# Decoder layer on eight cores: the last attention group reordered, eleven weight rows read back into buffers of their own, gathers spread out, idle products moved

### What does this kernel compute?

```python
def reference(x, ctx, ...):
    x = x + attn(layernorm(x), ...)        # 32 heads, 8 kv groups, rope, causal, plus 32 latent heads
    x = x + cross(layernorm(x), ctx, ...)  # 8 heads of 64, along the 64-token axis, below
    x = x + ffn(layernorm(x), ...)
    return x

def attn(x):
    q, k, v, lv = x @ w_q, x @ w_k, x @ w_v, x @ w_lv
    lk = (x @ w_lq) @ w_lk
    q, k, lk = rope(q), rope(k), rope(lk)
    return causal(q, k, v) @ w_o + causal(q, lk, lv) @ w_lo

def cross(q, k):                            # per sequence, channels = 64
    qh, kh, vh = Wq q, Wk k, Wv k
    qh = softmax(qh, over head channels) * SCALE; kh = softmax(kh, over positions)
    out = Wo ((kh @ vh^T)^T-product with qh) + bo
    return out / norm(out) * g * sqrt(64)

def ffn(x):                                 # 512 -> 1376 -> 512
    A, g = quant_act(x, ri_in, 128)         # 8-bit blocks of 16, last 128 channels twice
    Wg, Wu = quant_w(w_gate, ri_in), quant_w(w_up, ri_in)   # 4-bit blocks of 16, columns reordered
    h = silu(A @ Wg.T * g) * (A @ Wu.T * g)
    Am, gm = quant_act(h, ri_mid, 128)
    return Am @ quant_w(w_down, ri_mid).T * gm
```

### Which lines change?

SCHEDULE has its turns earlier, and its last part is one entry shorter. In the last group the transposes of the probabilities and the weighted values come earlier, and one output product less stands before them. Eleven rows of the last 22 are gathered to buffers that are no longer used then (five slots of `halves`, `qT`, `keys`, `pT`, and parts of `aT`), three before; the gathers, which were issued several at a time at the start, are issued singly between other work. Only 3 late backs stand ahead of the cross attention; three stand inside it, the others between the links of the two normalizations and behind them. Two tiles' softmax parts go from ScalarE to VectorE. Idle products are added before the first turn and before the cross attention and removed inside it. Two of three passes of the second part of the down product are moved ahead of the last turn of the hidden tile.

```diff
-SCHEDULE = "tttt tttdtd tbtbdtd tbtbtdt tbtdtt tbtdtdb dbddbdbbb"
+SCHEDULE = "tttt tttttd tbdttbd tbdttbt ttdttbd tbdtdbd bdddbbbb"
-TAIL = 2
-LATE = 8
+TAIL = 1
+LATE = 6
...
-EXTRA = 3
+EXTRA = FT
...
-    return mem.ring16[:, slot] if slot < RING else mem.halves[:, slot - RING]
+    return mem.ring16[:, slot] if slot < RING else mem.extra[slot - RING]
...
+FIRST_FILLS = {(1, 1): 2, (1, 2): 3, (2, 5): 4, (3, 1): 5, (3, 2): 6, (3, 5): 7}
+UP_GATHERS = {(1, 4): 0, (1, 5): 1, (2, 0): 2, (2, 1): 3}
+UP = 2 * FT
+LAST_FILLS = {1: [UP + 5], 2: [UP + 6], 3: [UP], 4: [UP + 7], 5: [UP + 1], 6: [UP + 2]}
+CROSS_FILLS = {1: UP - 2, 3: UP - 1}
...
+def freed_extra(i):
+
+    if i < HALF_SLOTS:
+        return "back", back_number(max(u for u in range(len(UNITS)) if u % HALF_SLOTS == extra_half(i)))
+    return (("S_full", KVH), ("S_full", KVH), ("AV_full", KVH), *[("o_done", 2 * KVH)] * 3)[i - HALF_SLOTS]
...
-            gather_rows(1)
             add_rope(2, 0)
             pool.wait_ge(s["eT_full"], KT)
-            for q in range(0, KT):
-                fill_ring(q)
+            fill_ring(0)
             add_rope(2, 1)
-            for q in range(KT, 2 * KT):
-                fill_ring(q)
+            fill_ring(1)
             add_rope(2, 2)
-            for q in range(2 * KT, RING):
-                fill_ring(q)
...
+            pe.wait_ge(s["idle_rdy"], 1)
+            keep_busy(7, TB0_row)
             pe.wait_ge(s["const_ld"], 16)
             pe.wait_ge(s["xn_rdy"], 1)
             turn_tokens(1, TB0, M.xn).then_inc(s["xT_full"], 1)
...
             out_projection(g - 1, 0, range(2, GROUP))
-            out_projection(g - 1, 1, range(0, 2))
             uses(g, 1)
             turn_probabilities(g)
+            out_projection(g - 1, 1, range(0, 2))
+            weighted_values(g)
+            uses(g, 2)
             out_projection(g - 1, 1, range(2, GROUP))
-            uses(g, 2)
             uses(g, 3)
-            weighted_values(g)
+            out_projection(g, 0, range(0, 2))
             uses(g, 4)
+            out_projection(g, 0, range(2, GROUP))
             uses(g, 5)
-            out_projection(g, 0, range(0, 2))
+            out_projection(g, 1, [0])
             uses(g, 6)
-            out_projection(g, 0, range(2, GROUP))
-            late(-2, -1)
-            out_projection(g, 1, [0])
-            late(-1, 0)
             turn_columns(1)
             out_projection(g, 1, [1])
+            late(-1, 0)
+            out_projection(g, 1, [2])
+            spread_maxima(1)
             late(0, 1)
-            out_projection(g, 1, [2])
-            late(1, 2)
-            spread_maxima(1)
             out_projection(g, 1, [3])
+            late(1, 3)
...
-            for v in range(2, LATE):
-                late(v, v + 1)
-                keep_busy(1, TB0_row)
+            keep_busy(5, TB0_row)
             pe.wait_ge(s["cq_ld"], 32)
             pe.wait_ge(s["xn_rdy"], 2)
             for t in range(4):
                 cross_project(t)
-            pe.wait_ge(s["u_out"], backs_before(MID + LATE))
+            pe.wait_ge(s["u_out"], backs_before(MID + 3))
+            keep_busy(8, filler(MID + 2))
             for t in range(CROSS):
                 cross_turn(t)
                 if t + 4 < CROSS:
                     cross_project(t + 4)
-                keep_busy(3, UB0_row)
+                if t in CROSS_BACKS:
+                    v = 3 + CROSS_BACKS.index(t)
+                    late(v, v + 1)
+                    pe.wait_ge(s["u_out"], backs_before(MID + v))
+                    keep_busy(1, filler(MID + v))
+                else:
+                    keep_busy(2, filler(MID + 2 + len([x for x in CROSS_BACKS if x < t])))
...
-            late(LATE, LATE + 2)
+            late(LATE, LATE + 1)
...
-            keep_busy(4, M.O[:, :])
+            late(LATE + 1, LATE + 3)
+            keep_busy(1, M.O[:, :])
...
-            keep_busy(7, M.O[:, :])
+            late(LATE + 3, LATE + 4)
+            keep_busy(5, M.O[:, :])
...
-            keep_busy(3, M.O[:, :])
+            late(LATE + 4, LATE + 5)
+            keep_busy(1, M.O[:, :])
...
                 project(M.PJ[h][:, cols], M.xT, M.onehot[:, :, cols], s["xp_full"])
-            for v in range(LATE + 2, NU_ROWS):
+                late(LATE + 6 - h, LATE + 7 - h)
+            for v in range(LATE + 7, NU_ROWS):
                 late(v, v + 1)
                 keep_busy(2, M.O[:, :])
...
             turn_hidden(1)
-            keep_busy(11, M.S[:, :])
+            down(1, range(2))
+            keep_busy(4, M.S[:, :])
             turn_hidden(2)
-            down(1)
+            down(1, range(2, 3))
             down(2).then_inc(s["yd_full"], 1)
...
+CROSS_BACKS = [3, 5, 6]
+
+
 def on_act(t):
 
-    return t in (1, 3, 5)
+    return t == 1
```

More of the change, by code:

```diff
@@ L196, in ring_slot @@
     first = 2 * FT
-    return q % RING if q < first else RING + q - first if q < first + EXTRA else (q - EXTRA) % RING
+    return q % RING if q < first else RING + q - first
 def ring_before(q):
@@ L244, in fills @@
     at = [[] for _ in USES]
-    left = list(range(RING, len(RING_ITEMS)))
+    left = list(range(RING, 2 * FT - 3))
     for v in range(MID):
@@ L248, in fills @@
             at[v].append(left.pop(0))
-    assert len(left) >= FT
-    return at, left
-FILLS, FILLS_LATE = fills()
+    assert not left
+    return at
+FILLS = fills()
+FIRST_FILLS = {(1, 1): 2, (1, 2): 3, (2, 5): 4, (3, 1): 5, (3, 2): 6, (3, 5): 7}
[3 more added lines that the diff above has]
+CROSS_FILLS = {1: UP - 2, 3: UP - 1}
 def backs_before(v):
@@ L267, in last_down_back, with extra_half @@
     return max(back_number(u) for u in range(len(UNITS)) if UNITS[u][0] == "down")
+def freed_extra(i):
+    if i < HALF_SLOTS:
+        return "back", back_number(max(u for u in range(len(UNITS)) if u % HALF_SLOTS == extra_half(i)))
+    return (("S_full", KVH), ("S_full", KVH), ("AV_full", KVH), *[("o_done", 2 * KVH)] * 3)[i - HALF_SLOTS]
+def extra_half(i):
+    return (len(UNITS) + i) % HALF_SLOTS
 def rope_columns(r):
@@ L340, in __init__ @@
         self.top, self.flag = few(2), few(1, I32)[0:1, :]
-        self.spare = few(1)
+        self.spare = few(4)
         self.gsc = few(10)
@@ L363, in __init__, with pair @@
         self.vals = sb("vals", [P, 2, (1 + GROUP) * HD])
+        def pair(room):
+            return room.bitcast(F16).rearrange("p (a n) -> p a n", a=2)
         self.s_sb = sb("s_sb", [P, HK, SEQ])
@@ L382, in __init__ @@
         self.halves = sb("halves", [P, HALF_SLOTS, 2, DM], F16)
+        a = self.aT[:, :, :, :].rearrange("p g a n -> p (g a n)")
+        self.extra = [self.halves[:, extra_half(i)] for i in range(HALF_SLOTS)] + \
+            [pair(self.qT[:, :, :].rearrange("p a n -> p (a n)")), pair(self.keys[:, 0:GROUP, :].rearrange("p a n -> p (a n)")),
+             pair(self.pT[:, :, :].rearrange("p a n -> p (a n)"))] + [pair(a[:, i * DM:(i + 1) * DM]) for i in range(3)]
         self.eT = [self.unit[:, 0:KT, :], d[:, 2:2 + KT, :]]
@@ L436 @@
 SEMAPHORES = (
-    "const_ld x_ld ctx_ld lq_ld cw_ld cq_ld ri_ld idx_ld first_q first_kv first_lk first_lv w_ld0 w_ld1 wo_ld0 wo_ld1 wo_ld2 "
+    "const_ld x_ld ctx_ld lq_ld cw_ld cq_ld ri_ld idx_ld first_q first_q2 first_kv first_lk first_lv w_ld0 w_ld1 wo_ld0 wo_ld1 wo_ld2 "
     "dve_own pool_own var_rdy root_rdy xn_rdy xT_full xT_rdy lq_full lq_rdy "
@@ L444 @@
     "ring_ld0 ring_ld1 ring_ld2 ring_ld3 ring_ld4 ring_ld5 ring_ld6 ring_ld7 ring_ld8 ring_ld9 ring_ld10 "
+    "ring_ld11 ring_ld12 ring_ld13 ring_ld14 ring_ld15 ring_ld16 ring_ld17 ring_ld18 "
     "idle_rdy bits16 x3_rdy onehot_rdy cq_full qs_rd cq_exp cq_rec cq_norm cq_norm_last cqT_full cqT_rdy y_full sq_rdy ss_full nrm_rdy inv_rdy inv_full red_in red_row red_most red_out "
@@ L504, in _ @@
             c = GROUP * HD
-            for name, cols in (("first_q", slice(0, c)), ("first_kv", slice(c, c + 2 * HD)), ("first_lk", None),
+            for name, cols in (("first_q", slice(0, c // 2)), ("first_q2", slice(c // 2, c)), ("first_kv", slice(c, c + 2 * HD)), ("first_lk", None),
                                ("first_lv", slice(c + 2 * HD, QKV))):
@@ L555, in gather @@
                                                in_offset=bass.IndirectOffsetOnAxis(ap=idx, axis=0))
+            nc.gpsimd.memset(M.idle[:, :], 0.0).then_inc(s["idle_rdy"], 1)
             if sweep is not None:
@@ L570, in _ @@
             nc.gpsimd.memset(M.spare[:, :], 0.0)
-            nc.gpsimd.memset(M.idle[:, :], 0.0).then_inc(s["idle_rdy"], 1)
             pool.wait_ge(s["const_ld"], 16)
@@ L575, in _, with gather_rows @@
             nc.gpsimd.tensor_copy(M.identh[:, :], ident).then_inc(s["bits16"], 1)
-            def gather_rows(m):
-                for k in range(KT):
+            def gather_rows(m, ks=range(KT)):
+                for k in ks:
                     gather(M.wraw[:, m, k, :], D["w_gu"][m], M.idx_in[:, k:k + 1]).then_inc(wg_ld[m], 16)
@@ L609, in fill_ring @@
```

(67 more changed lines are left out.)

### Where does the old version spend its time?

How to read it: one execution, slowest core, us unless ns; L and a number is a source line. 1 busy time by engine, 2 the same in 40 slices (tenths; PEclk the granted TensorE clock), 3 DMA queues, 4 the chain that set the end, 5 groups by cost and what they waited for, 6 DMA issues and landing times. The chain is left out here.

```text
span 334.3 us, 5509 instructions; the slowest of 8 cores (323.9 to 334.3 us)
## 1 busy us (share of the span) xinstructions
PE 299.6 (90%) x2079; PEld 191.7 (57%) x2079; DVE 204.4 (61%) x427; ACT 152.3 (46%) x288; POOL 160.9 (48%) x165
## 2 busy tenths in 40 slices
PE   1799999979969899999998999969759999999973
PEld 0766758645755675775774774544423466654431
DVE  2066657519699577877777677551446424937882
ACT  1106252214546537538457257465786553781110
POOL 3033361563657645866747447676527483211310
PEclk9999999979989999999999999996995699999999
DMA  7999999999964982995995450742523202100001
GB/s 167 317 333 283 310 331 334 314 333 320 334 228 141 298 314 91 319 333 156 271 358 192 157 186 36 217 185 63 160 86 69 75 17 63 25 2 1 0 2 40
DMA packets 14802, 62.36 MB, mean 187 GB/s; under 512 B 1872, under 2 KB 3040, under 8 KB 11824
## 3 DMA queue, kind: packets, MB, share of 16 engines
q1 hardware_dynamic: 7888, 42.19, 39.0%
q0 software_dynamic: 3776, 14.11, 14.0%
q10 hardware_dynamic: 3104, 5.64, 4.4%
HBM read 56.03 MB, written 5.90 MB: 185 GB/s over the span
## 5 line engine op out<-in xcount | busy, mean ns | idle before, releaser
L1406 PE MATMUL O<-wo,aT 128*128 128x512 f32 x128 | 64.8, 631 | 1.8 <-ACT aT L720 1.8
L604 POOL TENSOR_TENSOR halves<-unit,halves 128x512 f16<-128x512 f32 (+2 forms) x34 | 38.4, 1128 | 14.6 <-ACT halves L720 14.5
L596 POOL TENSOR_TENSOR unit<-unit,w_scale 128x512 f32<-128x512 f32 (+1 forms) x22 | 23.3, 1058 | 39.0 <-ACT unit L756 38.9
L754 ACT ACTIVATE unit<-unit 128x512 f32<-128x512 f32 (+2 forms) x34 | 20.8, 610 | 44.2 <-DVE unit L964 42.7
L1406 PEld LDWEIGHTS O<-wo,aT 128*128 128x128 f32 x128 | 23.3, 202 | 19.9 <-issue 17.8
L1359 PE MATMUL PJ<-xT,qkv_room 128*128 128x128 f32 x256 | 33.3, 288 | 0.9 <-DMA qkv_room<-w_qkv 0.9
L1359 PEld LDWEIGHTS PJ<-xT,qkv_room 128*128 128x128 f32 x256 | 31.5, 202 | 2.8 <-issue 1.6
L720 ACT ACTIVATE halves<-unit 128x512 f16<-128x512 f32 (+2 forms) x34 | 20.9, 614 | 26.3 <-POOL unit L596 26.3
L1396 PE MATMUL PJ<-qkv_room,xT 128*128 128x512 f32 x64 | 31.1, 619 | 0.0
L961 DVE TENSOR_REDUCE u_rec<-UB 128x32 f32<-128x512 f32 (+2 forms) x34 | 22.6, 666 | 7.9 <-PE UB L1303 5.5
L939 DVE TENSOR_TENSOR rope<-PJ,const 64x512 f32<-64x512 f32 (+1 forms) x48 | 26.7, 555 | 0.7
(11 more groups left out here) (238 smaller groups left out, 574.5 us busy)
## 6 DMA issues: line engine op xcount, KB each, us to landing
qkv_room<-w_qkv SPq DMA_DIRECT2D x7, 2560.0 KB
wo<-w_o SPq DMA_DIRECT2D x16, 1024.0 KB, 14.9
scratch<-halves ACTq DMA_DIRECT2D x20, 256.0 KB, 6.2
qkv_room<-w_qkv SPq DMA_DIRECT2D x2, 1024.0 KB, 12.7
wlk<-w_lk SPq DMA_DIRECT2D x8, 256.0 KB, 11.3
qkv_room<-w_qkv SPq DMA_DIRECT2D x1, 512.0 KB, 11.1
scratch<-halves ACTq DMA_DIRECT2D x2, 192.0 KB
ring<-scratch,bits POOLq DMA_INDIRECT x19, 3.4
```

The lines of the kernel that those rows point to most:

```text
L596: nc.gpsimd.tensor_tensor(unit, unit, spread(scale_of(M, u), w // BLK), ALU.mult)\
L604: nc.gpsimd.tensor_tensor(lo, unit_of(M, u)[0:n, 0:w], hi, ALU.subtract).then_inc(s["quant"], 1)
L754: nc.scalar.activation(unit, unit, ACT.Copy, scale=WS, bias=ROUND).then_inc(s["raised"], 1)
L1406: ins = T.matmul(M.O[:, :], M.aT[:, g % 2, kind * GROUP + h, :], M.wo[:, q % WO_SLOTS, h, :], start=(q + h == 0), stop=(q == 2 * KVH - 1 a ...
```

### How long did it take before?

| | us |
|---|---|
| median of 3 runs | 334.25 (332.66 to 334.56) |
| the profiled execution | 336.13 |
| its span on the slowest core (core 7) | 334.3 |
| TensorE busy in that span | 299.6 (90%) |
| VectorE busy | 204.4 (61%) |
| GpSimd busy | 160.9 (48%) |
| ScalarE busy | 152.3 (46%) |

### What happened to the run time?

Slower: a run takes 2.6% more time than it did.

The changed kernel took 343.74 us (median of 4 runs, 342.66 to 344.29). The ratio to the kernel before is 1.026, with a 95% interval of 1.018 to 1.034. The forecast was 324 us, with a range of 318 to 331.

The account below looks back on a forecast made before the run. Bound by TensorE through the attention, then by short TensorE-VectorE chains, with the slowest core setting the time. 3 + 5 + 1.7 + 1.7 + 1 - 2.5 = 10 us, from 334.25 to 324 us; 318 to 331 us 8 times in 10.

Parts of the forecast that it names:

- strongest way to the other side: Reordered last attention group: a late gather or buffer stalls TensorE a few us, low clock holds some 15 us on one core; 337 us.
- Six late backs ahead of the cross attention: Before the cross attention: input ready at 242.1 us, first projection ran at 245.35; removing six gains about 3 us.
- The half clock in the cross attention: Cross attention: idle products fill the gaps ahead; about 5 us gained on core 7, nothing on cores that kept the clock.
- Three late backs fewer in the last run: Last run: three fewer late backs of 0.9 us each; VectorE ready at 295.1, turn's second half at 297.23; 1.7 us gained.
- Eight products of the down product off the end: End of the kernel: eight of the 20 products of 4.48 us leave it, gaining 1.7 us.
- The attention's order and gathers: Attention: taken as about 1 us less, since TensorE is nearly full there.
- The costs of two softmax tiles on VectorE and of backs inside the chains: Softmax tiles cost two times about 0.7 us, late backs inside the normalizations' chains about 1 us; 2.5 us in the sum.
- The idle products ahead of the first turn: Before the first turn: claimed to change nothing.
- The chance of 0.06 for slower: Whole kernel: chances given as 0.88 faster by over 0.5%, 0.06 within 0.5%, 0.06 slower.

### Why was the prediction wrong?

**The main cause.** The clock of some cores was cut, and the time is that of the slowest core. In all six executions of the changed kernel of which the cores are known where it was compared, at least two pairs of cores had mean granted clocks of 0.877 to 0.909; the one of them that was profiled shows what that is, a long stretch at a granted clock of 0.81. In the profiled one, four cores had about 159 us of it and took 333.9 to 341.9 us; the four others took 315.1 to 320.7 us with the same instructions. Three of the four executions of the kernel before stood at 333 to 335 us, and its profile has no 0.81; the fourth took 369.7 us. The cut costs a core 15 to 22 us: on one chip the medians of cut and uncut cores were 337.7 and 318.4 us with the change, 347.5 and 325.6 without, on another 334.8 and 319.9 with it, 347.4 and 325.7 without. The change itself takes 6 to 7 us off an uncut core.

**Is it the change that brings the cut on?** In part, as far as the counts go. The kernel before has it too: on the two chips of the experiments in 14 of 26 executions and 15 of 104 pairs of cores (a pair is cores 0 and 1, 2 and 3, and so on, and is cut when both have a mean clock under 0.93). The changed kernel had it there in 9 of 11 executions and 20 of 44 pairs, and on each chip on a die where the kernel before never did (cores 4 to 7 of one: 4 of 4 executions against 0 of 11; cores 0 to 3 of the other: 4 of 7 against 0 of 15). On the other die of each chip there was no clear difference (3 of 4 against 7 of 11, and 5 of 7 against 7 of 15). So the cut is more frequent with the change, on both chips, but the counts are small and the die was picked out after they were known. On those two chips, where both kernels were cut often, they tied: 346.1 against 347.7 us and 340.1 against 339.6. The 2.6% of the result sets a kernel cut in every execution that is known against three executions of the other that, by their times (333 to 335 us, where its uncut executions on the two chips of the experiments had a median of 333), were not cut; the clocks of their cores weren't recorded.

**The step that failed.** The prediction took the clock for a thing of each core alone, falling to half after gaps of 1.59 and 3.79 us and kept up by idle products, and it read the spread of the cores (323.9 to 334.3 us) so. That reading of the half clock holds: of the 9.4 us between a core at 324.9 us and the slowest of before, 5.0 us arose in the cross attention (25.85 against 30.83 us from its first turn to the feed-forward's input). The failed step is that it left out the other level, of which the profile of before shows nothing. Its strongest way to the other side was a late gather with the half clock for 15 us, 337 us. That was the wrong mechanism: on the slowest core after, TensorE was busy 30.00 of the 30 us up to 245 us, the end of the reordered last group, and the slow cores have less idle time on TensorE, not more (40.00 of 40 us busy from 140 to 180 us, against 37.66 on an uncut core). A stall of a few us did come, but behind the attention and not in it (below), and it is the smaller part.

**The terms of the sum,** on cores not cut (one at 324.9 us before, one at 315.1 after), and on the slowest ones where these differ:
- Six late backs ahead of the cross attention, forecast 3 us: the first projection came 4.2 us earlier beyond what the attention gave. Undersized by 1.2 us there. On the slowest core after, the term did not come at all: from the last output product to the first projection it took 11.4 us, against 7.1 on the slowest core before and 4.0 on the uncut core compared here. ScalarE waited 6.4 us there in the copy of a late back, which stands ahead of the square root that the projection needs, and the projection ran at the half clock (2.08 us against 1.13). For what the copy waited isn't known. The wait doesn't depend on the cut: in an execution without a cut pair four cores of one die had it (2.4 to 6.3 us) and took 318.4 to 326.9 us, the four others had none and took 315.6 to 317.3 us. In the profiled execution compared here it is some 7 of the 27 us between the slowest core and the fastest, and by the medians above most of the rest is the cut.
- The half clock in the cross attention, forecast 5 us on the slowest core and nothing elsewhere: the core compared here, which kept its clock before and after, gained 1.4 us from the first turn to the feed-forward's input. The slowest core of before took 30.8 us for that way (251.1 to 282.0), and this one 24.5 (240.8 to 265.3). But the new idle products don't always keep the clock up: in another execution of the changed kernel an uncut core ran from 242 to 258 us at 0.50 and took 31.4 us for that way (240.3 to 271.7), and 324.4 us in all. So this term comes on some cores and not on others.
- Three late backs fewer in the last run, forecast 1.7 us: 1.2 us, from the feed-forward's input to the first gate product (16.4 us down to 15.2).
- Eight products of the down product off the end, forecast 1.7 us: 1.2 us, from 313.9 to 324.9 (11.0 us) down to 305.3 to 315.1 (9.8 us).
- The attention's order and gathers, forecast 1 us: 2.0 us on these cores. The change also loads the first query weights in two parts, for which the sum had no term and which no run tries alone.
- The costs of two softmax tiles on VectorE and of backs inside the chains, 2.5 us: they don't show as a loss, since the stages they stand in are all shorter, but no run measures them alone.
- The idle products ahead of the first turn, forecast nothing: taken out alone, uncut cores stayed at 319.4 us against 319.9.

That the sum of 10 us meets the 9.8 us of these two cores is in part luck. Its 5 us for the half clock were meant for the slowest core alone; without them the terms give 5 us for a core that kept its clock, and such cores gained 9.8 us in this comparison of the second fastest with the fastest, and 6 to 7 us in the medians of all uncut cores. Executions of the changed kernel without any cut pair took 323.5 and 328.4 us, against a median of 333.1 for such executions of the kernel before on the same chip, a gain of 5 to 10 us; there were only two of them in 17. The chance of 0.06 for slower was far too small.

**What the runs exclude.** The idle products at the start aren't the cause: without them all 5 executions had cut pairs (14 of 20), and the kernel before with them had 6 of 24 pairs cut, against 8 of 44 without. The gathers issued singly don't bring it on alone: 4 of 44 pairs, against 7 of 60 for the kernel before. The changed kernel with the old schedule and the old batches of gathers had 6 of 24, the whole change 11 of 28 on that chip. No single piece was shown to carry it.

**What stays open.** By what the changed kernel meets the cut more often. The current drawn by cores that are all dense at once is a possible reason and was only argued. The Trainium skill, "TensorE: Matmul & The Clock Gate", section "Seeing it yourself", states that a peak-current limiter takes a whole die to 13/16 of the clock soon after a third core of the die starts dense matmuls, and holds it while the load lasts. The level agrees (0.81). That a whole die goes down together isn't borne out by the traces: in the profile after, all four cores of a die were cut, but cores 2 and 3 from 25 to 184 us and cores 0 and 1 from 135 to 294 us of their own time, and in a profile on another chip cores 6 and 7 were cut from 135 to 294 us and cores 4 and 5 of their die at no time. As each core's times count from its own start, the first of these would fit the statement if the two pairs had started some 110 us apart, which the traces can't say; the second would fit only if cores 4 and 5 had not run during the cut at all. Nor does it end with the load: core 2 left the level with TensorE still busy. Where a stretch begins isn't arbitrary either. In the profiles of the changed kernel, with and without its first idle products, it was at 25 us once, at 117 to 118 us twice and at 135 us three times, on different pairs and in different executions (by the trace's records of the clock). What singles out these places isn't known.

### What carries over to other kernels?

Work out the gain on cores at the same clock, but forecast the time of all eight with the share of executions in which a pair is cut: for this program, with TensorE 90% busy on eight cores, one profile without the 0.81 level didn't show that the level was absent (14 of 26 executions of the same kernel had a cut pair), and here a cut of 15 to 22 us outweighed a gain of 6 to 7. Read the clocks of all cores and both dies of several executions before a time is put down to an edit. The wait on ScalarE behind the attention shows that an entry taken off TensorE's list gains nothing on a core where the copy next to it, ahead of the chain in ScalarE's own list, is late (6.4 us on the slowest core). When one piece of a change is tried alone, take along what shares an engine's queue with it: the new schedule with single gathers, but without the earlier rotary sums, cost 11 us on uncut cores.

### What did the runs show of the hardware that was not expected?

- A third level of the granted clock, 0.81, on TensorE while it is busy nearly all of the time (35.00 of 35.00 us), with dips to 0.50 inside it. Every stretch that lay wholly inside a span lasted about 159 us (158.9 to 159.6), in the changed kernel, in it without its first idle products and in the kernel before with the new schedule; on core 2 of the result's profile it ended with TensorE still busy (39.59 us of the 40 from 185 to 225 us). Cores can spend longer at the level than one such stretch: five of the 20 cut pairs of the changed kernel on the two chips of the experiments had mean clocks of 0.81 to 0.84 and took 346 to 358 us, where one stretch gives a mean of about 0.90. No profile caught such a pair.
- It comes to cores in pairs: in the profiles both cores of a pair have it, never one alone, and they enter and leave it within 0.4 us of each one's own time.
- At 0.81 a 128x512 float32 product took 703 to 705 ns against 596 to 598 at 1.00, from the groups of instructions between 60 and 180 us:

```profile
L1445 PE MATMUL O<-wo,aT 128*128 128x512 f32 x66 | 37.9, 705 | 0.0
...
L1435 PE MATMUL PJ<-qkv_room,xT 128*128 128x512 f32 x32 | 18.1, 703 | 0.0
```

```profile
L1445 PE MATMUL O<-wo,aT 128*128 128x512 f32 x74 | 35.1, 598 | 0.0
L1435 PE MATMUL PJ<-qkv_room,xT 128*128 128x512 f32 x40 | 18.8, 596 | 0.0
...
L1331 PE MATMUL UB<-const,w_room 128*128 128x128 f32 x76 | 11.7, 277 | 5.8 <-DVE unit L997 5.8
```

The first fence is core 2, cut, the second core 4, not cut. Core 4 has 5.8 us of waits for VectorE there; core 2 has 0.1 in that group, so its slower TensorE hides the waits. That is a likely reason why a stretch of 159 us at 0.81, which is 30 us of TensorE's clock lost (0.19 x 159), costs a core of the changed kernel only 15 to 19 us.
